# First step's projections of a decay attention moved into the tail of the stage before it

## What was changed

The queries and keys of decay's step 0 are projected, activated and split in the tail of the gated stage, and so are its first values; the weights of the second pair are loaded there too, once the first are split. The decay stage begins with the scores of step 0. The second half's normalization takes its reciprocal root from GpSimd and is applied after the masks of step 0; its two turns stand in steps 1 and 2. The loads for the grouped attention (640, 512 and 1024 KB) are issued after the sync engine's work of step 0, in place of before all loads but the first decay table. In step 17 (PAIRS + 1) the reciprocal root of the first half's RMS norm is a power on GpSimd in place of a Sqrt on ScalarE and two operations on VectorE. The last root stays on ScalarE.

```diff
+    def power(self, pool, half=0):
+        cols = slice(4 * half, 4 * half + 4)
+        pool.wait_ge(self.var_ready, self.so["var_ready"] + half + 1)
         for kind in range(1 if self.rms_too is None else 2):
-            pool.tensor_tensor(self.rstd[:, kind, 0:4], self.var[:, kind, 0:4], self.c.half_power[:].broadcast_to((P, 4)), ALU.pow).then_inc(self.rstd_ready, 1)
+            pool.tensor_tensor(self.rstd[:, kind, cols], self.var[:, kind, cols], self.c.half_power[:].broadcast_to((P, 4)), ALU.pow).then_inc(self.rstd_ready, 1)
...
+            following.load_second(sp)
...
+            following.low_queries(dve, 0)
             for t in range(TPB):
                 outputs(BATCH - 1, t)
+            following.low_keys(dve, 0)
...
+            act.activation(following.table[:], c.iota[:, 0:1], ACT.Silu)
+            following.queries_out(act, 0, 0)
             copy_out(2 * BATCH - 1)
+            following.keys_out(act, 1, 0)
+            following.values_out(act, 2, 0)
...
+                if n == STEPS - 1:
+                    pe.wait_ge(following.qk_split, 1)
+                    pe.wait_ge(p_ready, STEPS - 1)
+                    following.first_in(pe, 0, 0)
+                    keep_warm(c, pe, ps[:, 1, :], 3)
                 if n >= 4 and n % 2 == 0:
                     values((n - 4) // 2)
-            keep_warm(c, pe, ps[:, 1, :], 4)
+            following.first_in(pe, 1, 1, [0])
             values(QUADS - 1)
-            keep_warm(c, pe, ps[:, 1, :], 4)
+            following.first_in(pe, 1, 1, [1])
+            pe.wait_ge(following.qk_out, 1)
             for t in range(TPB):
                 turn_outputs(BATCH - 1, t)
+            pe.wait_ge(p_ready, STEPS)
+            following.first_values_in(pe, 2)
...
+    def first_in(self, pe, bank, part, ks=range(KD)):
+        cols, half = slice(part * P, (part + 1) * P), slice(0, TOK // 2)
+        mm = split_product(pe, self.c.ps[:, bank, :], lambda k: self.wh[:, k, cols], lambda k: self.wl[:, k, cols],
+                           lambda k: self.c.xTh[:, k, half], lambda k: self.c.xTl[:, k, half], ks, opens=0 in ks, closes=KD - 1 in ks)
+        if KD - 1 in ks:
+            mm.then_inc(self.qk_ps, 1)
+
+    def first_values_in(self, pe, bank):
+        pe.wait_ge(self.v_split, 1)
+        for t in range(2):
+            cols = slice(t * P, (t + 1) * P)
+            mm = split_product(pe, self.c.ps[:, bank, t * D:(t + 1) * D], lambda k: self.c.xTh[:, k, cols], lambda k: self.c.xTl[:, k, cols],
+                               lambda k: self.wvh[:, k].rearrange("p j n -> p (j n)"), lambda k: self.wvl[:, k].rearrange("p j n -> p (j n)"), range(KD))
+        mm.then_inc(self.v_ps, 1)
...
+    def load_second(self, sp):
+        sp.wait_ge(self.qk_split, 1)
+        self.load_qk(sp, 1)
+        sp.wait_ge(self.v_split, 1)
+        self.load_v(sp, 1)
+        sp.wait_ge(self.g_split, 1)
+        self.load_g(sp, 1)
+        sp.wait_ge(self.o_split, 1)
+        self.load_o(sp, 1)
...
+        SECOND_AT = 1
 
         @block.sync
         def _(sp):
             sp.dma_start(decay[:], c.dram["decay"][0]).then_inc(decay_in, 16)
-            following.load(sp)
-            pre.load_qk(sp, 1)
-            pre.load_g(sp, 1)
-            pre.load_o(sp, 1)
-            pre.load_v(sp, 1)
...
+                if s == 0:
+                    following.load(sp)
...
+            pool.wait_ge(qk_ps, 2)
+            pre.split_qk(pool, 1)
+            norm.power(pool, 1)
             pool.memset(ones[:], 1.0).then_inc(zeros, 1)
             pool.memset(sq_sum[:], 0.0).then_inc(zeros, 1)
             pool.wait_ge(zeros, 2)
-            pool.wait_ge(qk_ps, 2)
-            pre.split_qk(pool, 1)
...
+                if s == PAIRS + 1:
+                    pool.wait_ge(var_ready, 1)
+                    pool.tensor_tensor(stat[:, 0, 0:4], stat[:, 1, 0:4], c.half_power[:].broadcast_to((P, 4)), ALU.pow).then_inc(rs_ready, 1)
...
-                dve.tensor_scalar(stat[:, 0, cols], ps[:, 3, 0:4], 1.0 / (H1 * HD1), EPS, ALU.mult, ALU.add).then_inc(var_ready, 1)
+                dve.tensor_scalar(stat[:, 1, cols], ps[:, 3, 0:4], 4.0 / (H1 * HD1), 4.0 * EPS, ALU.mult, ALU.add).then_inc(var_ready, 1)
 
             def scale(half):
-                cols = slice(4 * half, 4 * half + 4)
-                dve.wait_ge(sd_ready, half + 1)
-                dve.reciprocal(stat[:, 2, cols], stat[:, 1, cols]).then_inc(rs_ready, 1)
-                dve.wait_ge(rs_ready, 2 * half + 1)
-                dve.tensor_scalar(stat[:, 0, cols], stat[:, 2, cols], 0.5, None, ALU.mult).then_inc(rs_ready, 1)
-                dve.wait_ge(rs_ready, 2 * half + 2)
+                if half == 1:
+                    dve.wait_ge(sd_ready, 1)
+                    dve.reciprocal(stat[:, 0, 4:NT], stat[:, 2, 4:NT]).then_inc(rs_ready, 1)
+                dve.wait_ge(rs_ready, half + 1)
 
             norm.moments(dve, range(6, NT))
             norm.variance(dve, 1)
-            norm.factors(dve, 1)
-            norm.apply(dve, 1)
-            low_queries(0)
-            low_keys(0)
-            norm.low(dve, 1)
             for s in range(STEPS + 1):
                 if s < STEPS:
                     mask(s, 0)
                     mask(s, 1)
+                if s == 0:
+                    norm.factors(dve, 1)
+                    norm.apply(dve, 1)
...
+                if s in (SECOND_AT, SECOND_AT + 1):
+                    norm.low(dve, 1, [s - SECOND_AT])
...
-            norm.preload(act)
-            norm.root(act)
-            norm.apply_act(act, 1)
-            queries(0)
-            keys(0)
-            values_of(0)
-            norm.high(act, 1)
...
+                    norm.high(act, 1, [s - SECOND_AT])
...
-                if s == PAIRS + 1:
-                    root(0)
-            root(1)
+                    pre.values_out(act, 3, s + 1)
+            root()
...
+                if s in (SECOND_AT + 1, SECOND_AT + 2):
+                    pe.wait_ge(*norm.split_part(1, s - SECOND_AT - 1))
...
-            queries_keys(0)
-            values_in(0)
-            norm.turn(pe, 1)
             for s in range(STEPS + 1):
                 if s < STEPS:
                     scores(s)
-                if s == 0:
-                    norm.split(pe, 1)
...
+                    norm.turn(pe, 1, [s - SECOND_AT])
...
-        n2 = Norm(c, ctx, "n2", c.y, c.x, (7, 7, 6, 7), own=(2, 4))
+        n2 = Norm(c, ctx, "n2", c.y, c.x, (7, 7, 5, 5), own=(2, 4), powers=True)
```

More of the change, by code:

```diff
@@ L116, in __call__, with split_product @@
         self.eng.wait_ge(self.sem, self.base + self.n)
-def split_product(pe, out, wh, wl, xh, xl, ks):
+def split_product(pe, out, wh, wl, xh, xl, ks, opens=True, closes=True):
     passes = [(wh, xl), (wl, xh), (wh, xh)]
@@ L124, in split_product @@
         for w, x in passes:
-            mm = pe.matmul(out, w(k), x(k), start=(n == 0), stop=(n == 3 * len(ks) - 1))
+            mm = pe.matmul(out, w(k), x(k), start=(opens and n == 0), stop=(closes and n == 3 * len(ks) - 1))
             n += 1
@@ L512, with __init__ @@
     HALF_TILES = NT // 2
-    def __init__(self, c, ctx, tag, src, dst, banks, rms=False, weight=None, rms_too=None, own=(2, 2)):
+    def __init__(self, c, ctx, tag, src, dst, banks, rms=False, weight=None, rms_too=None, own=(2, 2), powers=False):
         def sb(name, shape, dt=F32):
@@ L519, in __init__ @@
         self.turned = dst if rms_too is None else rms_too
+        self.powers = powers
         if not c.norm_tiles:
@@ L529, in __init__ @@
         self.so = dict(c.norm_counts)
-        raised = {"w_in": 16 if weight is not None else 0, "stat_done": NT, "mean_done": NT + (2 if rms else 6 if rms_too is not None else 0), "var_ready": 2, "sd_ready": 1,
+        raised = {"w_in": 16 if weight is not None else 0, "stat_done": NT, "mean_done": NT + (2 if rms else 6 if rms_too is not None else 0), "var_ready": 2, "sd_ready": 0 if powers else 1,
                   "rstd_ready": 5 if rms_too is not None else 2, "shift_ready": 2, "n_ready": sum(own), "n_ready_act": 8 - sum(own),
@@ L573, in factors @@
         at = self.so["rstd_ready"] + (2 * kinds - 1) * half + (kinds - 1 if half == 0 else 0)
-        if half == 1:
+        if half == 1 and not self.powers:
             dve.wait_ge(self.sd_ready, self.so["sd_ready"] + 1)
@@ L608, in root @@
         act.activation(self.sd[:, 0:kinds], self.var[:, 0:kinds, 4:NT], ACT.Sqrt).then_inc(self.sd_ready, 1)
-    def power(self, pool):
-        pool.wait_ge(self.var_ready, self.so["var_ready"] + 1)
+    def power(self, pool, half=0):
+        cols = slice(4 * half, 4 * half + 4)
+        pool.wait_ge(self.var_ready, self.so["var_ready"] + half + 1)
         for kind in range(1 if self.rms_too is None else 2):
-            pool.tensor_tensor(self.rstd[:, kind, 0:4], self.var[:, kind, 0:4], self.c.half_power[:].broadcast_to((P, 4)), ALU.pow).then_inc(self.rstd_ready, 1)
```

(68 more changed lines are left out.)

## The program it belongs to

```python
x = _layernorm(x + L0_attn(x))          # linear attention
x = _layernorm(x + L0_ffn(x))           # "gated" attention, 16 heads of 16
x = _layernorm(x + L1_attn(x))          # "decay" attention, 32 heads of 64
x = _layernorm(x + L1_ffn(x))           # grouped attention and routed experts

# the decay attention
qkv = silu(hidden @ qkv_w.T)                       # q, k, v of 32 heads
# computed in blocks with a state, which is the same as, for each head,
#   attn_i = sum over j <= i of (q_i . k_j) * exp(-slope * (i - j)) * v_j
attn = _rmsnorm(attn, norm_w)                      # x * rsqrt(mean(x^2) + EPS) * norm_w
return sigmoid(hidden @ gate_w.T) * attn @ out_w.T
```

## Baseline

| what | value |
|---|---|
| time, median of 3 runs | 984.86 us (984.86 to 986.37) |
| the profiled execution: its time, its span | 985.95 us, 983.9 us |
| TensorE busy in the span | 899.7 us (91%) |
| VectorE, ScalarE, GpSimd busy | 652.3, 421.6, 451.6 us |
| a projection matmul of 512 columns in the steps (L125), one to the next | 0.23 us |
| the decay table of a step, 384 KB, median from issue to landing | 3.7 us |
| the gated stage's last instruction ends; the decay stage's first begins | 212.72 us; 213.00 us |
| TensorE busy from 244 to 304 us and from 304 to 364 us | 59.01 and 60.00 us of 60 |

### Its profile

The page is one execution under the profiler, slowest core; times in us unless marked ns, Lnnn a source line. Parts: engine busy times, 40 slices in busy tenths (PEclk is TensorE's granted clock), DMA queues, the critical chain, the costliest instruction groups (busy, mean ns, idle before and its releaser), DMA issues. The chain is left out here.

```text
span 983.9 us, 17744 instructions
## 1 busy us (share of the span) xinstructions
PE 899.7 (91%) x6537; PEld 734.5 (75%) x6537; DVE 652.3 (66%) x1162; ACT 421.6 (43%) x1010; POOL 451.6 (46%) x409
## 2 busy tenths in 40 slices
PE   9998999978999999999999889999999978699970
PEld 5676666756888888888888669889888855588860
DVE  3587778963666555566665688777887669355436
ACT  4333365643454545645455345443324442233322
POOL 2000400005666666667766255546454416688405
PEclk9999999998999999999999899999999998899995
DMA  5001000033333433234332101130000032644014
GB/s 190 1 2 26 8 2 2 2 114 110 110 92 97 124 99 111 87 94 127 99 110 61 54 12 49 49 132 3 1 1 1 1 129 113 214 151 161 28 39 123
DMA packets 53315, 72.05 MB, mean 73 GB/s; under 512 B 4976, under 2 KB 45040, under 8 KB 51952
## 3 DMA queue, kind: packets, MB, share of 16 engines
q1 hardware_dynamic: 51696, 66.72, 21.4%
q0 software_dynamic: 1536, 4.20, 1.3%
HBM read 61.73 MB, written 9.18 MB: 72 GB/s over the span
## 5 line engine op out<-in xcount | busy, mean ns | idle before, releaser
L1724 ACT ACTIVATE e_probs<-ps,e_neg_max 128x256 f32<-128x256 f32 (+1 forms) x128 | 52.2, 420 | 121.9 <-DVE e_neg_max L1650 121.9
L1217 DVE TENSOR_TENSOR d_s_m<-ps,d_decay 128x768 f32<-128x768 f32 x64 | 58.3, 952 | 41.8 <-PE ps L1404 41.6
L125 PE MATMUL ps<-xTl,d_wh 128*128 128x512 f32 x192 | 81.1, 422 | 3.6 <-POOL d_wl L1064 3.3
L1603 POOL TENSOR_TENSOR e_q_T<-xT 128x512 f32<-128x512 f32 x32 | 41.0, 1283 | 81.6 <-DVE xT L1638 81.6
L125 PE MATMUL ps<-xTh,d_wh 128*128 128x512 f32 x192 | 76.6, 399 | 0.0
L125 PE MATMUL ps<-xTh,d_wl 128*128 128x512 f32 x192 | 76.4, 398 | 0.0
L1316 ACT ACTIVATE d_gated_hi<-d_gated 128x512 fp32r<-128x512 f32 x32 | 20.2, 632 | 117.7 <-DVE d_gated L1223 117.7
L125 PE MATMUL ps<-f_wl,wh_gated 128*128 (+2 forms) x184 | 65.0, 353 | 2.1 <-DVE f_wl L2131 0.7
L613 POOL TENSOR_TENSOR n_rstd<-n_var,half_power 128x4 f32<-128x4 f32 x5 | 5.1, 1024 | 131.9 <-DVE n_var L560 131.9
L1062 POOL TENSOR_TENSOR d_wh<-d_stage,d_nought 128x512 fp32r<-128x512 f32 x32 | 42.4, 1324 | 48.8 <-PE ps L125 36.3
L125 PE MATMUL ps<-f_wh,wl_gated 128*128 (+2 forms) x184 | 63.1, 343 | 0.0
(11 more groups left out here) (385 smaller groups left out, 2926.3 us busy)
## 6 DMA issues: line engine op xcount, KB each, us to landing
d_decay<-in_decay SPq DMA_DIRECT2D x32, 384.0 KB, 3.7
f_stage<-in_w_experts SPq DMA_DIRECT2D x8, 1536.0 KB, 6.9
d_stage<-in_w_decay SPq DMA_DIRECT2D x32, 256.0 KB, 3.0
d_stage<-in_w_decay SPq DMA_DIRECT2D x32, 128.5 KB, 3.5
d_stage_v<-in_w_decay SPq DMA_DIRECT2D x32, 128.0 KB, 2.4
d_stage<-in_w_decay SPq DMA_DIRECT2D x32, 128.0 KB, 2.3
slot_rows<-warm SPq DMA_DIRECT2D x1, 2944.0 KB, 10.3
slot_outs<-f_rows SPq DMA_DIRECT2D x23, 128.0 KB, 2.4
```

The costliest lines, as they stand in the source:

```text
L125: mm = pe.matmul(out, w(k), x(k), start=(n == 0), stop=(n == 3 * len(ks) - 1))
L1217: dve.tensor_tensor(s_m[:, s % 2, 2 * b:2 * b + 2, :], ps[:, 2 + 2 * b:4 + 2 * b, 0:CAUSAL], decay[:], ALU.mult).then_inc(sm_ready, 1)
L1603: pool.tensor_tensor(dst, by_cos[:, n % 2, :], by_sin[:, n % 2, :], ALU.add).then_inc(roped, 1)
L1724: ex = act.activation(probs[:, s % KEPT, i, cols], ps[:, 2 + i, cols], ACT.Exp, bias=neg_max[:, s % 4, t, i:i + 1], accum_out=sums[:, s % ...
```

## Measured

The edit hardly moved the run time (-0.47%).

The changed kernel takes 981.05 us (median of 9 runs, 977.93 to 985.81) against 986.11 us for the kernel before on the same chips: a ratio of 0.9953, 95% interval 0.994 to 0.9965. By the ratio it is faster by 4.6 us (0.47%), about half of what was forecast, and its time is outside the range. Every ratio in this document is of fast executions alone: three slow ones (1283.06 us of the kernel with the grouped loads first, 1484.47 and 1775.05 us of the kernel before) are in none, though the first still counts in that kernel's median of 975.56 us, which is 975.29 us without it.

What follows compares the result with a forecast made beforehand. TensorE is busy nearly all the time inside decay steps, so the seam into decay counts: minus 9.6 there, plus 1.0 turns, minus 1.5 root, plus 0.7 clock give minus 9.4 us, 975.5 us, range 972.5 to 979.5.

Steps and rivals of the forecast that it cites:

- The seam: Opening of decay: step 1's scores start at about 224.0 us instead of 233.60, 9.6 us sooner.
- the gated stage's tail end 0.5 us later: End of the gated stage: first values projected and copied behind the last outputs make the tail end about 0.5 us later.
- the new bound that I named: Step 0 of decay: the first decay table, issued at 213.5 us, lands 3.7 us later, at 217.2; masks add 1.8 us.
- The second half's turns: Steps 1 and 2: the second half's turns, 1.0 us of TensorE, move in there and add 1.0 us.
- The root of step 17: Step 17: TensorE's 1.5 us wait behind ScalarE, which loaded tables for the root, goes: minus 1.5 us.
- the way in which the kernel would end slower: Steps 1 and 2: 2.1 MB of grouped loads ahead of weights and decay tables stall both, 12.8 us, 988.3 us; slower 0.03.
- the likeliest case: Whole kernel: minus 9.4 us, 975.5 us; faster by over 0.2% given 0.92.
- The clock: Before step 0's masks: TensorE stands some 2 us, which may lower its clock for a while; allowed plus 0.7 us.

Runs made afterwards that it cites:

- the kernel with the grouped loads first: The changed kernel with the grouped loads back behind the first decay table at the start of decay: 975.56 us, ratio 0.9888 to the kernel before; again 976.41 us, 0.9914.
- one faster kernel: The changed kernel with both the grouped loads and the first decay table loaded in the gated stage: 973.2 us, ratio 0.987; again 973.82 us, 0.9881.

## Review

### Why the forecast of minus 9.4 us was wrong by half

**The main cause of the outcome.** The kernel is 4.6 us faster because weights that step 1 needs are no longer late, and it is not faster by more because other data became late. The second pair's weights, loaded in the gated stage as the only change to the kernel before, gave 0.9954 of its time, as much as the whole change (0.9953). The moved projections, normalization and root without the moved loads gave 0.9996, nothing: TensorE then stood 8.10 us for the same weights instead of 3.34. With the weights early, that work does bring 4 to 6.5 us more, but the grouped loads, 2176 KB now queued between step 0 and the table and weights that steps 2 and 3 use, took about as much away: with them moved to the start of the decay stage, and nothing else changed, the kernel took 975.56 us (ratio 0.9888, and 0.9914 in further runs), about what was forecast for the change. That the weights alone and the whole change come out alike is the sum of these two.

**The seam, forecast minus 9.6 us at step 1's scores: about right, in part by luck.** In the kernel before these start at 233.60 us. Where no half clock fell in the trace ahead of them, with the grouped loads out of the way, they started at 222.80, which is 10.8 us sooner; in two traces of the changed kernel they started 7.0 and 9.6 us sooner, both behind a stretch at half clock near 56 us that is worth 1.5 us. Two terms in it were off. I had the gated stage's tail end 0.5 us later; without that stretch the decay stage opened at 212.33 us instead of 213.00, 0.7 us sooner. What I had not read is the clock of the tail: the kernel before was granted 0.83 from 203 to 213 us, in both traces with the old tail, and none of the twelve traces with the new tail has such a stretch there. And the new bound that I named, the landing of the first decay table 3.7 us after its issue, is real but moves from trace to trace: 4.1 us in the first trace of the changed kernel, where VectorE waited 1.65 us for it, and 2.9 in the second, where it waited 0.47. The move of that table into the gated stage brought step 1 another 0.6 to 0.9 us nearer to step 0 in traces in which it had landed early.

**The second half's turns, plus 1.0 us: right.** With the grouped loads away, steps 1 and 2 took 10.46 and 10.44 us from scores to scores, against 10.03 and 10.02 before; 0.85 us in all.

**The root of step 17, minus 1.5 us: right.** From the scores of step 18 to those of step 19 it took 11.54 us before and 9.98 after; with the root back on ScalarE, 11.54 again. The Trainium skill gives 1283 ns for a table load (ScalarE: Activation LUTs, "What ACT_TABLE_LOAD costs"); the trace agrees, with 1.28 us for each of three. It adds a drain of about 1380 ns to every switch; the first 0.21 us Sqrt here started 0.01 us behind the end of its load, and the load 0.02 us behind the end of the operation before it (401.15 to 401.74 us), so no such gap stands on either side.

**The step that failed: the grouped loads had no term in the sum.** I wrote of them only as the way in which the kernel would end slower, at 12.8 us for two stalled steps, and left them out of the likeliest case. The sum needed one line. Worked out afterwards, as an estimate, with the times of the changed kernel's trace: the sync engine is free for these loads at 230.4 us; 2176 KB of them, 256 KB of weights and the 384 KB of the table are 2.88 MB, 7.6 us at the 380 GB/s that the full queue moved in the kernel before, and a table alone lands 3.7 us after its issue, 2.7 us more than its own bytes take; together 240.7 us, where VectorE wants the table at 235.9. Measured: the table was issued at 233.08 us, landed 7.8 us later and was used at 240.97, and VectorE had waited 5.12 us (5.76 in a second trace). The masks of step 2 end late, TensorE stands 1.32 us before the turn and 1.80 before the scores of step 3, and steps 2 and 3 are 13.85 us apart (14.51 in the second trace) instead of 10.44. That is 3.4 to 4.1 of the 4.8 us by which forecast and result differ, and in the second trace another 1.1 us at half clock behind it. With 1024 of the 2176 KB taken out of the way the steps were 11.97 us apart, so that the loss grows with what stands before the table. The Trainium skill says why order counts (DMA: Bandwidth & Descriptors, "Queues, rings and completion order"): the transfers that the sync engine issues share its rings on the 16 DMA engines, which take descriptors in ring order. The trace agrees: the table's landing went from a median of 3.7 us to 7.8 us with these loads ahead.

**The clock, plus 0.7 us: the right kind of term, and only one of the places.** I allowed it for the wait before step 0's masks. In one trace the clock was 0.76 from 220 to 227 us behind that wait, in the other 1.00. The stretch near 56 us, 1.5 us, stood in both of the changed kernel's traces and not in that of the kernel before, which makes the comparison of these traces look worse by as much; it comes and goes with the execution, since two traces of one faster kernel differ in it, with spans of 970.2 and 976.5 us. Such stretches are likely why the changed kernel's times reach from 977.93 to 985.81 us, but its slowest executions left no trace, so that this is not shown.

The balance by trace, in us: minus 7.0 at step 1 (with 1.5 of half clock near 56 us, and the half clock behind the first wait, in it), plus 0.4 in step 1 to 2, plus 3.8 in step 2 to 3, minus 0.4 in step 3 to 4, minus 0.3 to step 18, minus 1.6 by the root, minus 0.2 to step 31, plus 0.4 in the rest: minus 4.8, as the spans have it.

### What to carry to other kernels

When a load is moved to a later place, list what is issued behind it in the same queue, and give it a term: its bytes over the rate that the queue shows, plus its issue time, against the slack of the first transfer behind it. A stage's opening is bound by its latest landing, so move the loads first and the work second; here the weights' loads alone gave a ratio of 0.9954 and the work alone 0.9996, while on top of early loads the same work gave 4 to 6.5 us. And an idle queue 100 us earlier (from 111 to 213 us the sync engine issued nothing) was the free place for all of them, the grouped weights and the first table too: 973.2 us and 973.82 us, ratios 0.987 and 0.9881, the fastest version.

Read a difference between two traces only after the stretches ahead of the change are laid side by side. Here 1.5 us of it arose near 56 us, and the first instruction that the change moves, a load, is issued at 104.97 us.

### What was not expected of the hardware

TensorE was granted half of its clock with next to no idle time before it. From 52 to 56 us it was busy 2.95 of 4 us, with one wait of 0.92 us, in both the kernel before and the changed one; then the granted clock was 0.57 in one and 1.00 in the other (1.2 and 2.4 GHz are the two levels), and 1.5 us were lost. Of the fourteen traces seven have this stretch, beginning between 54.8 and 56.6 us. Most matmuls of that stretch use 32 rows or 16 columns of the array. The Trainium skill says that the clock's watch runs free of the kernel, so that the same kernel is met differently from run to run (TensorE: Matmul & The Clock Gate, "What's actually happening"); by that rule, the traces agree: same instructions, one with a stretch of half clock and one without. Why it comes after so little idling, none of these runs tells apart.

A wait of TensorE of 2.54 us before the projections of step 1 was followed by a half clock (0.76 from 220 to 227 us); one of 2.73 us in the same place, in the trace of the kernel with the root back on ScalarE, was not (1.00), and neither were those of 1.38 to 1.59 us in other traces. The stretch near 56 us, 3.4 us at the lower level, cost 1.5 us; whether as much is paid behind a single stall differs from trace to trace.

The same transfer, the first decay table of 384 KB issued at the start of the decay stage behind an empty queue, landed after 2.9 to 3.1 us in eight traces and after 4.1 to 4.3 us in three others, that of the kernel before among them. The slow landings of 4.1 and 4.3 us stand in front of the waits of 2.54 and 2.73 us. Why they differ, no run shows.
